# Sums of squares over four heads added on VectorE, and the norm's root spread by a DMA

**Profiler page.** How to read it: one execution, slowest core, us unless ns; L and a number is a source line. 1 busy time by engine, 2 the same in 40 slices (tenths; PEclk the granted TensorE clock), 3 DMA queues, 4 the chain that set the end, 5 groups by cost and what they waited for, 6 DMA issues and landing times.

```text
span 1476.5 us, 21506 instructions; the slowest of 8 cores (1471.9 to 1476.5 us)
## 1 busy us (share of the span) xinstructions
PE 1435.1 (97%) x7736; PEld 695.6 (47%) x7736; DVE 735.0 (50%) x1244; ACT 507.1 (34%) x590; POOL 134.1 (9%) x372
## 2 busy tenths in 40 slices
PE   2999999999999999999999999999999999999998
PEld 1555544544454454455544444545444444444443
DVE  4673567655556664457665455565322322322324
ACT  4433344454434444345445444542211011011010
POOL 4551000001000000100000010000000000000000
PEclk9999999999999999999999999999999999999999
DMA  9921777576867757867678587562143343343341
GB/s 220 280 95 26 122 119 132 107 133 117 136 112 125 140 97 128 145 122 131 108 127 146 112 140 129 101 136 90 29 140 101 103 139 102 104 138 102 106 123 57
DMA packets 46471, 177.90 MB, mean 120 GB/s; under 512 B 5280, under 2 KB 13472, under 8 KB 34080
## 3 DMA queue, kind: packets, MB, share of 16 engines
q0 software_dynamic: 20736, 109.06, 44.0%
q1 hardware_dynamic: 25632, 67.47, 13.8%
HBM read 260.40 MB, written 25.17 MB: 193 GB/s over the span
## 4 chain that ended last, share of the span: by engine, by line
PE 92%; DVE 3%; DMA 2%; issue 1%; POOL 1%; SPq 0%; DVEq 0%; ACT 0%; POOLq 0%; ACTq 0%
PE pP L411 72%; PE pP L407 14%; DMA xtile<-x 2%; DVE kv_f L476 1%; PE pTR L335 1%; PE pSS L376 1%; PE pO L370 1%; PE pSC L354 1%; PE pKV L346 1%; PE pO L368 1%; DVE sT L489 1%; DVE pnr L508 0%; DVE wacc L443 0%; PE pO L325 0%; PE pSS L325 0%
## 5 line engine op out<-in xcount | busy, mean ns | idle before, releaser
L411 PE MATMUL pP<-xnT,wsl 128*128 128x512 bf16 x4096 | 915.2, 379 | 0.0
L411 PEld LDWEIGHTS pP<-xnT,wsl 128*128 128x128 bf16 x4096 | 396.3, 98 | 452.8 <-issue 0.6
L718 ACT ACTIVATE pnr<-pnr 128x2048 bf16<-128x2048 bf16 x128 | 243.9, 1906 | 107.5 <-DMA pnr<-pn 107.5
L411 PE MATMUL pP<-O_sb,wsl 128*128 128x512 bf16 x1024 | 223.5, 379 | 0.0
L602 DVE TENSOR_TENSOR s<-pP,rsq_rep 128x512 f32<-128x512 f32 x64 | 44.2, 691 | 270.2 <-PE pP L411 270.2
L697 ACT ACTIVATE g_t<-pP,biasW 128x512 bf16<-128x512 f32 x64 | 44.0, 688 | 366.0 <-PE pP L411 366.0
L407 PE MATMUL pP<-wsl,xnT 128*128 128x512 bf16 x768 | 168.2, 379 | 0.0
L411 PEld LDWEIGHTS pP<-O_sb,wsl 128*128 128x128 bf16 x1024 | 100.2, 98 | 120.8
L407 PEld LDWEIGHTS pP<-wsl,xnT 128*128 128x128 bf16 x768 | 74.6, 98 | 87.8
L476 DVE SCALAR_TENSOR_TENSOR kv_f<-kv_f,bd,pKV 128x128 f32<-128x128 f32 x224 | 77.6, 347 | 76.2 <-PE pKV L346 57.1
L508 DVE TENSOR_TENSOR pnr<-pnr 128x2048 bf16<-128x2048 bf16 x64 | 78.1, 1220 | 46.5 <-ACT pnr L718 46.5
(11 more groups left out here) (91 smaller groups left out, 891.3 us busy)
## 6 DMA issues: line engine op xcount, KB each, us to landing
pnr<-pn POOLq DMA_DIRECT2D x64, 1024.0 KB, 10.2
wsl<-wproj POOLq DMA_DIRECT2D x48, 512.0 KB, 11.7
xtile<-x SPq DMA_DIRECT2D x16, 1024.0 KB, 16.1
xT_fc<-xT SPq DMA_DIRECT2D x16, 1024.0 KB, 6.5
outT<-outb SPq DMA_DIRECT2D x64, 256.0 KB, 2.5
wffn_scr<-wst SPq DMA_DIRECT2D x64, 128.0 KB, 2.2
wsl<-wffn_scr SPq DMA_DIRECT2D x16, 512.0 KB, 7.0
wsl<-wout POOLq DMA_DIRECT2D x16, 512.0 KB, 5.2
```

Source lines behind the costliest of these rows:

```text
L411: i = e.matmul(pP[G % 3][:], wsl[w % NW][:, c * 128:(c + 1) * 128], rhs[:, c * T + b * 512:c * T + (b + 1) * 512], start=(c == 0), stop=(c ...
L718: e.activation(out=half, in_=half, func=AF.Tanh, scale=0.5).then_inc(a_pn, 1)
```

**Old kernel.**

| what | value |
| --- | --- |
| time, median of 3 runs | 1479.32 us |
| profiled execution, its own time | 1478.26 us |
| its span, slowest core | 1476.5 us |
| spans of the 8 cores | 1471.9 to 1476.5 us |
| granted TensorE clock, all cores | 0.999 to 1.000 |
| TensorE busy | 1435.1 us, 97%, 7736 matmuls |
| VectorE busy | 735.0 us, 50% |
| ScalarE busy | 507.1 us, 34% |
| chain of waits | TensorE 92%, VectorE 3%, DMA 2% |

**Reference program.**

```python
xn = layernorm(x)
q, k, v = split_heads(silu(xn @ w_qkv.T))           # 16 heads x 128
for each block of tokens:                            # state kv per head
    o  = (q * q_decay) @ kv + ((q @ k.T) * diag_decay) @ v
    kv = block_decay * kv + (k * k_decay).T @ v
var  = mean(o * o, axis=-1)                          # over 16 heads x 128 dims
o    = norm_w * (o * rsqrt(var + 1e-6))
s    = (sigmoid(xn @ w_gate.T) * o) @ w_out.T
w    = einsum((sigmoid(pweight) - sigmoid(nweight)), exps * sigmoid(mask)) * scale
g    = silu(xn @ w.T + bias)
out  = x + s * g
```

**Change tried.** ScalarE squares the first head of each four into a tile of its own for each 512 tokens (`sq4[c]`). The squares of the other three go to one tile `sq`, and VectorE adds it to `sq4[c]`, in bf16. `ss` is left for the fourth head alone: 16 matmuls instead of 64. The four spreading matmuls, their selector `sel_f` and the copies from PSUM go; SyncE stores the four rows of the root to DRAM and loads them back into all 128 partitions. To make room, the four wide constants come in a transfer of their own, into a part of `kv_bf`.

```diff
@@ make_order
         for rank, kind in enumerate(("k", "kv", "o", "sc", "ss")):
+            if kind == "ss" and h % 4 != 3:
+                continue
...
-    for g in range(NTG):
-        order[NHEADG + 6].append(("rb", g, 0))
@@ tiles
+    csa = kv_bf[:, T // 2:T].bitcast(F32)
-    sq = [sb(esH, f"sq{i}", (128, 512), BF16) for i in range(2)]
+    sq = sb(esH, "sq", (128, 512), BF16)
+    sq4 = [sb(esH, f"sq4_{i}", (128, 512), BF16) for i in range(NTG)]
-    sel_f = sb(esD, "sel_f", (128, 512), F32)
...
+    def sums_done(h, c):
+        return 12 * (h // 4) + 4 * (h % 4 - 1) + c + 1
@@ tensor_program
-                e.wait_ge(a_sq, 4 * h + c + 1)
-                e.matmul(pSS[:], ones_at(c), sq[c % 2][:], start=(h == 0 and c == 0),
+                e.wait_ge(v_sqa, sums_done(h, c))
+                e.matmul(pSS[:], ones_at(c), sq4[c][:], start=(h == 3 and c == 0),
                          stop=(h == NH - 1 and c == 3)).then_inc(pe_ss, 1)
-                elif kind == "rb":
-                    if a == 0:
-                        e.wait_ge(v_rsq, 1)
-                    if a == 3:
-                        e.wait_ge(a_rb, 1)
-                    e.matmul(pRB[a][:], sel_f[:, a * 128:(a + 1) * 128], rv[:],
-                             start=True, stop=True).then_inc(pe_rb, 1)
@@ vector_program, "o"
                                        op0=ALU.mult, op1=ALU.mult).then_inc(v_og, 1)
+                if h % 4:
+                    if h % 4 == 1:
+                        e.wait_ge(a_sq, 4 * (h - 1) + c + 1)
+                    else:
+                        e.wait_ge(v_sqa, sums_done(h - 1, c))
+                    e.tensor_tensor(out=sq4[c][:], in0=sq4[c][:], in1=sq[:],
+                                    op=ALU.add).then_inc(v_sqa, 1)
@@ vector_program, group O and last "ss"
                 if fc == 0:
-                    e.wait_ge(a_rb, tg + 1)
+                    e.wait_ge(d_rb, 16)
-                    mark(e.memset(sel_f[:], 0.0))
-                    settle()
-                    for g in range(NTG):
-                        e.memset(sel_f[32 * g:32 * g + 1, g * 128:(g + 1) * 128], 1.0)
@@ scalar_program
-                    if n >= 2:
-                        e.wait_ge(pe_ss, n - 1)
-                    e.activation(out=sq[b % 2][:], in_=pO[:], func=AF.Square).then_inc(a_sq, 1)
+                    if a % 4 == 0:
+                        if a > 0:
+                            e.wait_ge(pe_ss, a - 4 + b + 1)
+                        dst = sq4[b]
+                    else:
+                        if sums_done(a, b) > 1:
+                            e.wait_ge(v_sqa, sums_done(a, b) - 1)
+                        dst = sq
+                    e.activation(out=dst[:], in_=pO[:], func=AF.Square).then_inc(a_sq, 1)
-                elif kind == "rb":
-                    e.wait_ge(pe_rb, a + 1)
-                    e.copy(out=rsq_rep[:, a * 512:(a + 1) * 512], in_=pRB[a][:]).then_inc(a_rb, 1)
@@ sync_program
         e.dma_start(out=csb[:], in_=consts_ap).then_inc(d_cst, 16)
+        e.dma_start(out=csa, in_=constsA_ap).then_inc(d_cst, 16)
...
         load_ffn(2)
+        e.wait_ge(v_rsq, 1)
+        for g in range(NTG):
+            e.dma_start(out=rsq_dram[:, g * 512:(g + 1) * 512],
+                        in_=rv[32 * g:32 * g + 1, :]).then_inc(d_rs, 16)
+        e.wait_ge(d_rs, 16 * NTG)
+        e.dma_start(out=rsq_rep[:], in_=rsq_dram.broadcast_to([128, T])).then_inc(d_rb, 16)
```

More of the change, by code:

```diff
@@ L25 @@
 NG = NFC * NTG
+_CA = {name: (128 * i, 128 * i + 128) for i, name in enumerate(("id", "rampq", "idx", "tri"))}
+CAW = 512
 _CO = {}
 _off = 0
-for _name, _w in [("id", 128), ("rampq", 128), ("idx", 128), ("tri", 128), ("rampk", 1),
-                  ("slope", NH), ("pb2", NH * NBITS), ("nb2", NH * NBITS), ("exps", NBITS),
-                  ("mw", NBITS), ("bexps", NBITS), ("scale", 1), ("bscale", 1)]:
+for _name, _w in [("rampk", 1), ("slope", NH), ("pb2", NH * NBITS), ("nb2", NH * NBITS),
+                  ("exps", NBITS), ("mw", NBITS), ("bexps", NBITS), ("scale", 1), ("bscale", 1)]:
     _CO[_name] = (_off, _off + _w)
@@ L142, in build_program @@
     pn_ap = din("pn", (NFC, 4, 128, 4096))
+    constsA_ap = din("constsA", (128, CAW))
     consts_ap = din("consts", (128, CW))
@@ L145, in build_program @@
     outT_ap = nc.dram_tensor("outT", [D, T], F32, kind="ExternalOutput").ap()
+    rsq_dram = nc.dram_tensor("rsq_scr", [1, T], F32, kind="Internal").ap()
     wffn_dram = nc.dram_tensor("wffn_scr", [NFC, 128, NFC * 128], BF16, kind="Internal").ap()
@@ L162, in build_program @@
     pX = [pO[:].bitcast(BF16), pSS[:].bitcast(BF16)]
-    pRB = [pKV, pSC, pO, pKV]
     id_bf = sb(es, "id_bf", (128, 128), BF16)
@@ L230, in cc @@
     def cc(name):
+        if name in _CA:
+            a, b = _CA[name]
+            return csa[:, a:b]
         a, b = _CO[name]
@@ L248, in build_program @@
     d_xT = [sem(f"d_xT{i}") for i in range(2)]
+    d_rs = sem("d_rs")
+    d_rb = sem("d_rb")
     d_out = [sem(f"d_out{i}") for i in range(4)]
@@ L257, in build_program @@
     pe_ss = sem("pe_ss")
-    pe_rb = sem("pe_rb")
     v_own = sem("v_own")
@@ L273, in build_program @@
     v_og = sem("v_og")
+    v_sqa = sem("v_sqa")
     v_w = sem("v_w")
@@ L290, in build_program @@
     a_pn = sem("a_pn")
-    a_rb = sem("a_rb")
     a_rt = sem("a_rt")
     order, pieces = make_order()
+    def sums_done(h, c):
+        return 12 * (h // 4) + 4 * (h % 4 - 1) + c + 1
     def ones_at(g):
@@ L553, in cut_masks @@
                 [128, h1 - h0, 128]), op=ALU.mult))
-        e.wait_ge(d_cst, 16)
+        e.wait_ge(d_cst, 32)
         e.tensor_scalar_mul(out=krel[:], in0=cc("slope"), scalar1=cc("rampk"))
@@ L620, in vector_program @@
                 elif kind == "ss" and a == NH - 1 and b == 3:
-                    e.wait_ge(pe_ss, 4 * NH)
+                    e.wait_ge(pe_ss, NH)
                     e.wait_ge(pe_o, 4 * NH)
-                    mark(e.memset(sel_f[:], 0.0))
-                    settle()
-                    for g in range(NTG):
-                        e.memset(sel_f[32 * g:32 * g + 1, g * 128:(g + 1) * 128], 1.0)
                     e.tensor_scalar(out=ry[:], in0=pSS[:], scalar1=1.0 / D, scalar2=1e-6,
@@ L877, in host_inputs @@
     consts = np.zeros((128, CW), dtype=np.float32)
+    constsA = np.zeros((128, CAW), dtype=np.float32)
     def setc(name, val):
+        if name in _CA:
+            a, b = _CA[name]
+            constsA[:, a:b] = val
+            return
         a, b = _CO[name]
@@ L914, in host_inputs @@
         "consts": consts,
+        "constsA": constsA,
         "normw": C(norm_w.reshape(NH, 128).T),
```

**Outcome.** Run time went down by 0.51%.

| what | before | after |
| --- | --- | --- |
| time, median of 6 runs | 1478.65 us | 1471.28 us |
| ratio to before, 95% interval | 1 | 0.9949 [0.9937, 0.9961] |
| span of the profiled execution, slowest core | 1476.5 us (core 7) | 1469.7 us (core 1) |
| spans of the 8 cores | 1471.9 to 1476.5 us | 1461.8 to 1469.7 us |

The kernel is 7.4 us faster, about half of the 13.9 us that the forecast's sum took off TensorE's stream, and above its range.

What follows compares the result with a forecast made beforehand. The prediction took TensorE to bound the kernel in every stage the change touches. It summed 1479.3 - 10.5 (sums of squares) - 3.4 (spreading) + 0.3 (start) = 1465.7 us and predicted 1465.5 us, range 1462 to 1470.

Steps and rivals of the forecast that it cites:

- the forecast's sum: Whole kernel: 1479.3 less 10.5 for sums of squares and 3.4 for spreading matmuls, plus 0.3 at the start, gives 1465.7 us.
- Sums of squares: TensorE in the heads: a page's 64 pSS matmuls become 16; 48 removed at 0.22 us each save 10.5 us.
- whatever leaves this stream leaves the time: TensorE's chain of waits: a head's steps follow without a gap, so all work removed from TensorE shortens the kernel.
- Spreading matmuls: End of the heads: 64 fp32 matmuls at 0.216 us each go, with the wait before the next group; saves 3.4 us.
- The store and broadcast: After the root: a small store (2.2 us) and a 1 MB load (6.5 us) should be hidden, in place near 1054.5 to 1057.
- the forecast's danger: Strongest way to slower: store and broadcast take some 35 us instead of 9, TensorE stands, time about 1482 us.
- Additions on VectorE: Heads: 48 additions of 0.3 to 0.4 us, some 17 us in all, on a half-idle engine; next head output does not wait.
- The step that failed: Kernel start: constants come by one more transfer ahead of x, costing at most some tenths of a microsecond; 0.3 in the sum.

**Why the prediction was too low.**

The main cause is at the start: one more transfer of constants ahead of the first tile of the input x let another queue's loads go first, and TensorE got to the attention 4.8 us later. The forecast's sum took 13.9 us off, for sums of squares and spreading matmuls, and added 0.3 us for that transfer, 13.6 us in all; the spans of the slowest cores became 6.8 us shorter. Of the 6.8 us that are missing, 4.5 lie at the start and 2.3 in the heads.

**Sums of squares: the mechanism right, the size too high on the slowest cores.** The forecast took 48 matmuls at 0.22 us, 10.5 us, out of TensorE's stream, and reckoned that whatever leaves this stream leaves the time. From the first to the last transposes of k, the cores with the fewest waits went from 901.5 to 891.6 us, 9.9 us less; the slowest cores from 905.1 to 896.9, 8.2 us less. TensorE's waits on these slowest cores, the transposes of k (`pTR`) for ScalarE's copy of k and the scores (`pSC`) for VectorE's last reading of their bank (waited for, us in total, times, longest), before:

```profile
PE pTR L335 <- ACT k_dim L675: 2.7, 2, 1.6
PE pSC L354 <- DVE sT L489: 1.9, 6, 0.3
```

and after:

```profile
PE pTR L349 <- ACT k_dim L686: 3.9, 4, 1.6
PE pSC L368 <- DVE sT L496: 2.8, 8, 0.7
```

They grew by 2.1 us, which with the 8.2 makes 10.3. The chain of waits of after, in order of time, shows what stands behind one of them: a load of bit weights on which ScalarE waits before it can empty the bank of k.

```profile
691.83 10.19 DMA pnr<-pn
...
703.91 0.59 ACT k_dim L686
...
704.75 0.61 PE pTR L349 x8
```

The waits for ScalarE differ from core to core in both kernels, 0 to 2.7 us before and 0 to 3.9 after. Those for VectorE are 1.9 us on every core of the two kernels without the additions (the kernel before, and the same with the constants split) and 2.3 to 3.3 us on every core of the four with them. Of this growth 0.4 us is one wait near the last heads that has no addition in front of it and whose cause is not shown. The rest, 0.2 to 1.0 us on 15 of the 32 cores, stands directly behind additions. One such place in the timeline of after, core 1: the addition, the reading of the scores behind it, the next scores waiting for that.

```profile
485.93 0.41 DVE L516 TENSOR_TENSOR sq<-sq,sq 128x512 bf16<-128x512 bf16 x1
486.26 0.68 DVE L496 TENSOR_TENSOR sT<-pSC,mask_all 128x512 bf16<-128x512 f32 x1
...
487.09 0.38 PE L368 MATMUL pSC<-q_dim,k_dim 128*128 128x128 bf16 x4 [0.32 <-DVE sT L496]
```

The metric takes the slowest core. In every execution compared here one core of each pair (0 and 1, 2 and 3, 4 and 5, 6 and 7) took longer than the other, and not always the same one. In the kernel before the two spans differ by 3.3 us on average, with the constants split by 3.6, and in the four kernels with the additions by 4.4 to 4.6. So the heads of the change give the slower core of a pair about 1 us less than the other. Why the cores of a pair differ is not shown.

**Spreading matmuls: right.** 3.4 us were forecast and 3.4 us came. The store and broadcast that replaced them were off the path, as forecast, with 4.3 us to spare; the forecast's danger, a transfer of some 35 us, was not near: the 1 MB load took 4.9 us.

**Additions on VectorE: nearly right.** The forecast had 0.3 to 0.4 us for each, and neither a head's output nor the sum of the fourth head waiting for one. They take 0.415 us, and no engine waits for their result, but on the slower cores TensorE waits up to 1.0 us for work that stands behind them on VectorE, 0.5 us on the slowest core of the changed kernel.

**The step that failed: "At the start the constants come by one more transfer ahead of x: at most some tenths of a microsecond."** It priced the extra transfer by its own length and took the queue behind it to shift by that much. It cost 4.8 us on the slowest cores by the trace and 3.7 to 3.9 us in the measured times, and this is the main reason why only 7.4 of 13.9 us came. In the kernel before, the input x was issued on SyncE's queue 0.05 us ahead of GpSimd's value weights and had the DMA engines almost to itself for the first 8 us. The second constant transfer put x 0.44 us behind them, and GpSimd's queue moved 0.39 MB in these 8 us instead of 0.06; the first tile was then read at 14.0 us instead of 10.1, and by the fourth tile TensorE stood idle for 3.8 us, started 2.1 us late and ran the next stretch at a granted clock of 0.50, 1.2 GHz, for another 2.7 us.

The runs show this from both sides. With the constants in one transfer again, and all the rest of the change, the kernel took 1467.1 us. With the split alone, added to the kernel before, it took 1482.1 us against 1478.4. With the wide constants issued from ScalarE's queue, so that x kept its place, it took 1466.2 us, 12.3 less than before. With matmuls of no use in TensorE's idle time, and x as late as in the change, the clock stayed up and the kernel took 1469.3 us, beside 1471.3 for the change as it is.

The Trainium skill, in "DMA: Bandwidth & Descriptors", section "Queues, rings and completion order", says that each DMA engine takes turns between the queues that have work for it, one whole packet at a time. Later in the load this case's traces agree: from 10 to 14 us SyncE's queue moved 72 packets and GpSimd's 71 in the kernel before, 92 and 90 in the changed one. At the beginning they do not show such turns: from 4.2 to 6.5 us the changed kernel moved 45 packets of GpSimd's and 5 of SyncE's, though x had been issued at 1.98 us.

TensorE's granted clock fell to 0.50 while it stood idle before the fourth tile, on the slowest core for 3.8 us, and on other cores right behind that wait; on the one core that stood for only 1.80 us it did not fall, and that core's span was 1461.8 us. The length of the wait alone does not tell: with the split alone one core stood for 3.48 us and kept 1.00, and with the constants in one transfer another stood for 2.88 us and fell to 0.50 behind it. The Trainium skill, in "TensorE: Matmul & The Clock Gate", section "Part 1: The HAM clock gate", knows two states of the clock, full and half, set by how busy the array has been. The records of 1.00 and 0.50 agree with that.

What is left with x in its place lies in the heads. On the slowest cores of the two kernels in which x kept its place they took 896.6 and 897.3 us, as in the changed kernel (896.9), so the late start is not what is missing there. With the wide constants on ScalarE's queue the span of the slowest core is 11.4 us shorter than before: 8.5 us in the heads, where 10.5 were forecast, and 3.4 in the spread, less 0.4 at the start. The missing 2.0 us are of the size of the waits that grew on the slower cores; why those for ScalarE grew is not shown.

**What to carry to other kernels.**

A change to the steady state can be paid for at the start: before adding a small transfer to a queue, look at what stands behind it and at which other queue wants the same DMA engines at that moment, and put it where it lets nothing overtake. Work added to an engine that is half idle can still delay what stands behind it in that engine's program. Price a delay of the first loads at TensorE twice, once for the wait and once for the clock that the wait may cost. When a gain comes out at half its size, compare one milestone per stage in both traces: three subtractions found the stage here.

**What the runs showed of the hardware.**

- With one more transfer of 256 KB ahead of it and 0.47 us of later issue, a 1 MB load could be read only 3.9 us later (14.0 against 10.1 us), while another queue's loads, issued 0.44 us ahead of it, moved first.
- Matmuls of no use can shorten a stage: 14 of them kept the granted clock at 1.00 where it had been 0.50 for nearly 7 us, and the next block stood at 53.92 instead of 56.81 us.
- The record of the clock does not show everything: in both kernels the first eight transposes took 1.01 us with 1.00 on record. That is as long as eight at a recorded 0.50 took (at 46.33 us); later ones at 1.00 took 0.61 us.
- In every execution compared here one core of each pair (0 and 1, 2 and 3, 4 and 5, 6 and 7) was longer than the other, by 2.3 to 5.9 us, and which one it was changed from execution to execution.
- A load that reads one 8 KB row of DRAM into 128 partitions took 4.9 us, less than the 6.4 us of an ordinary 1 MB load in the same kernel.
